# Square roots of the node tiles on VectorE, in steps between the comparisons of a sort

**Trace summary.** The page is one execution under the profiler, slowest core; times in us unless marked ns, Lnnn a source line. Parts: engine busy times, 40 slices in busy tenths (PEclk is TensorE's granted clock), DMA queues, the critical chain, the costliest instruction groups (busy, mean ns, idle before and its releaser), DMA issues.

```text
span 1123.6 us, 19463 instructions
## 1 busy us (share of the span) xinstructions
PE 967.6 (86%) x6859; PEld 888.9 (79%) x6859; DVE 628.5 (56%) x1873; ACT 235.8 (21%) x703; POOL 781.8 (70%) x932
## 2 busy tenths in 40 slices
PE   5999689898998998898999897789887787888886
PEld 4988567797998888898898786689777677777785
DVE  2476423856556655466576235577546656556643
ACT  3655400021221222222122121212101111111111
POOL 4424177677777777777777775676777777777774
PEclk9999855698988988999998897899889999888999
DMA  6311133233333333333333332343333333333332
GB/s 201 115 57 57 51 104 106 87 108 106 112 109 104 113 107 105 114 108 105 112 109 107 111 107 75 97 134 94 110 112 111 110 105 114 112 112 109 111 104 76
DMA packets 61471, 118.03 MB, mean 105 GB/s; under 512 B 13715, under 2 KB 37762, under 8 KB 61378
## 3 DMA queue, kind: packets, MB, share of 16 engines
q0 software_dynamic: 35232, 96.25, 29.1%
q1 hardware_dynamic: 25954, 20.28, 5.8%
q10 hardware_dynamic: 192, 0.27, 0.1%
HBM read 103.88 MB, written 12.88 MB: 104 GB/s over the span
## 4 chain that ended last, share of the span: by engine, by line
POOL 53%; PE 20%; issue 18%; DVE 3%; DMA 3%; SPq 2%; ACT 1%; ACTq 0%; DVEq 0%; POOLq 0%
POOL msgs L622 31%; POOL msgs L639 21%; PE bank L1635 4%; PE bank L1526 3%; PE bank L1518 3%; PE bank L1772 3%; POOL rstd L601 1%; PE bank L1793 1%; PE bank L1655 1%; POOL rstd L608 1%; DMA msg_table<-yrow 1%; PE bank L1708 1%; DMA msgs<-msg_table,gidx 1%; PE bank L1707 1%; PE bank L1783 1%
## 5 line engine op out<-in xcount | busy, mean ns | idle before, releaser
L622 POOL DMA_INDIRECT msgs<-msg_table,gidx x416 | 400.4, 962 | 145.9 <-issue 123.4
L639 POOL DMA_INDIRECT msgs<-g_table,got_i x318 | 307.7, 968 | 97.9 <-issue 92.9
L1635 PE MATMUL bank<-oh,msgs 128*128 128x80 f32 x1664 | 240.8, 307 | 36.9 <-DMA msgs<-msg_table,gidx 36.7
L1635 PEld LDWEIGHTS bank<-oh,msgs 128*128 128x128 f32 x1664 | 231.2, 222 | 46.1 <-DMA msgs<-msg_table,gidx 32.2
L1772 PE MATMUL bank<-oh,msgs 128*128 128x128 f32 x1272 | 176.5, 290 | 63.5 <-DMA msgs<-g_table,got_i 54.2
L1772 PEld LDWEIGHTS bank<-oh,msgs 128*128 128x128 f32 x1272 | 160.7, 201 | 78.2 <-issue 52.8
L1314 DVE TENSOR_SCALAR oh<-bank,got_s,got_w 128x128 f32<-128x128 f32 x318 | 109.2, 402 | 82.2 <-PE bank L1772 82.0
L1159 DVE TENSOR_TENSOR aggT<-aggT,bank 128x160 f32 x52 | 16.6, 319 | 152.8 <-PE bank L1635 152.7
L1308 DVE TENSOR_SCALAR shared<-bank,near_dst 128x128 f32<-128x128 f32 x175 | 60.1, 344 | 61.4 <-PE bank L1783 60.7
L1793 PE MATMUL bank<-e_mem,shared 128*128 128x128 f32 x700 | 88.6, 288 | 3.0 <-DMA shared<-g_table 3.0
L1655 PEld LDWEIGHTS bank<-aggT,ihT 128*128 128x128 f32 x600 | 83.4, 221 | 8.1 <-DVE aggT L1159 5.7
(11 more groups left out here) (278 smaller groups left out, 1209.0 us busy)
## 6 DMA issues: line engine op xcount, KB each, us to landing
msgs<-msg_table,gidx POOLq DMA_INDIRECT x416, 2.7
msg_table<-yrow SPq DMA_DIRECT2D x48, 128.0 KB
msgs<-g_table,got_i POOLq DMA_INDIRECT x318, 2.7
g_table<-aggT SPq DMA_DIRECT2D x25, 128.0 KB
out_dram<-ih_raw SPq DMA_DIRECT2D x12, 256.0 KB, 2.7
xr<-in_x_dram SPq DMA_DIRECT2D x1, 1792.0 KB
xr<-in_x_dram SPq DMA_DIRECT2D x1, 896.0 KB, 5.3
shared<-g_table SPq DMA_DIRECT2D x7, 128.0 KB, 2.3
```

The lines of the kernel that those rows point to most:

```text
L622: pool.indirect_dma_start(msgs[:, b, j, :], None, msg_table, bass.IndirectOffsetOnAxis(ap=gidx[:, t:t + 1], axis=0)).then_inc(s_gathered[b ...
L639: pool.indirect_dma_start(slot_msg[:, 3 * (c % 6) + n, :], None, table, bass.IndirectOffsetOnAxis(ap=got_i[:, t:t + 1], axis=0)).then_inc( ...
L1635: last = pe.matmul(bank[b][:, k * P:k * P + width], msgs[:, b, j, k * P:(k + 1) * P], oh[:, b, j, 0:width], start=(j == 0), stop=(j == GRO ...
```

**Starting point.**

| | before |
|---|---|
| median of 3 runs | 1125.03 us (1124.18 to 1125.65) |
| time of the profiled execution | 1125.38 us |
| its span in the profile | 1123.6 us |
| PE (TensorE) busy | 967.6 us (86%) |
| DVE (VectorE) busy | 628.5 us (56%) |
| ACT (ScalarE) busy | 235.8 us (21%) |
| POOL (GpSimd) busy | 781.8 us (70%) |
| chain that ended last, by engine | POOL 53%, PE 20%, issue 18%, DVE 3%, DMA 3% |

**Task.**

```python
h = relu(layernorm(x))                              # eps 1e-5
msgs = relu(relu(h[src] @ W_rel[r].T + b) @ W_rel[r].T + b)   # r = type of the edge
agg = segment_sum(msgs, dst)
i, f, g, o = split(agg @ W_ih.T + b_ih + b_hh)
hn = sigmoid(o) * tanh(sigmoid(i) * tanh(g))
x = x + mlp3(hn)                                    # three small products
h = relu(layernorm(x))                              # (x - m) / sqrt(v + 1e-5), these are the roots of the change
aggr = segment_sum(edge_weight * h[dst], src) + (1 + eps) * h
h = relu(relu(aggr @ G_W1 + b1) @ G_W2 + b2)
x = x + (h - mean(h)) * scale * rsqrt(var(h) + 1e-10) + offset
```

**Patch.** The root leaves GpSimd. VectorE computes it from a first guess by an integer shift and subtraction on the bits of the number, and three Newton steps of three instructions each, with the factors -1/2 left to the end. The function is a generator of eleven steps, each tied to the one before by the new semaphore `s_guess`. In the first gather loop a batch of comparisons takes one step after each of its eight comparisons; what is left, or all eleven where no batch stands, is done in `finish_scale`, ahead of two last instructions that write `rstd` and `nbias`. GpSimd keeps the roots of the last layer norm (`row_root`).

```diff
@@ -209,6 +209,9 @@
         veps = sb("veps", [P, 2])
         rstd = sb("rstd", [P, 2])
         nbias = sb("nbias", [P, 2])
+        guess = sb("guess", [P, 1])
+        turned = sb("turned", [P, 1])
+        sized = sb("sized", [P, 2])
         hrow = sb("hrow", [P, D])
         hT = sb("hT", [P, KD, P])
         midT = sb("midT", [P, 2, KD, P])
@@ -269,7 +272,7 @@
         s_hn = sem("s_hn"); s_w1 = sem("s_w1"); s_x1 = sem("s_x1"); s_w2 = sem("s_w2"); s_x2 = sem("s_x2")
         s_w3 = sem("s_w3"); s_xr = sem("s_xr"); s_hrow1 = sem("s_hrow1")
         s_tr1 = sem("s_tr1"); s_hT1 = sem("s_hT1"); s_g = sem("s_g"); s_grow = sem("s_grow")
-        s_off = sem("s_off"); s_own = sem("s_own")
+        s_off = sem("s_off"); s_own = sem("s_own"); s_guess = sem("s_guess")
         s_gstored = sem("s_gstored")
 
         s_ofb = sem("s_ofb"); s_count = sem("s_count"); s_before = sem("s_before")
@@ -595,11 +598,6 @@
             for t in range(MID + 14, NT):
                 scale_bias0(t)
 
-            def root(n):
-
-                pool.wait_ge(s_veps, n + 1)
-                pool.tensor_tensor(rstd[:, 1:2], veps[:, 1:2], minus_half[:, 0:1], ALU.pow).then_inc(s_rstd, 1)
-
             def row_root(p):
 
                 pool.wait_ge(l_veps, p + 1)
@@ -626,8 +624,6 @@
                     for b in range(2):
                         pool.wait_ge(s_summed, 2 * i + b + 1)
                         gather(i, b, 0)
-                        if b == 1 and i > LAG:
-                            root(i - LAG - 1)
                         gather(i, b, 1)
 
                 pool.wait_ge(s_got, 1)
@@ -638,9 +634,6 @@
                     for n, t in enumerate(CHUNKS[c][1]):
                         pool.indirect_dma_start(slot_msg[:, 3 * (c % 6) + n, :], None, table,
                                                 bass.IndirectOffsetOnAxis(ap=got_i[:, t:t + 1], axis=0)).then_inc(l_got[c % 6], 16)
-                    for after, w in ((0, NT - 3), (4, NT - 2), (7, NT - 1)):
-                        if c == after:
-                            root(w)
                     for p in range(NPT - 1):
                         if c == ROWS_DONE[p]:
                             if p == 0:
@@ -662,8 +655,6 @@
                     pool.wait_ge(g_summed, g * NT)
                     pool.sem_inc(go_gather, 1)
                     gather_group(msg_table, g_gathered, 0)
-                with pool.Fori(0, NT) as w:
-                    root(w)
                 pool.wait_ge(s_gstored, 16 * NT)
                 with pool.Fori(0, NG) as g:
                     pool.wait_ge(h_staged, g * 16 + 16)
@@ -1175,10 +1166,36 @@
                 dve.tensor_tensor(x_tile(w), x_tile(w), bank[4][:, 0:D], ALU.add).then_inc(s_xr, 1)
                 stats(x_tile(w), w, 1, s_hrow1, w, w + 1)
 
-            def finish_scale(v):
-
-                dve.wait_ge(s_rstd, v + 1)
-                dve.scalar_tensor_tensor(out=nbias[:, 1:2], in0=mv[:, 1, 0:1], scalar=-1.0, in1=rstd[:, 1:2],
+            def root(v):
+
+                y, t, of = guess[:, :], turned[:, :], veps[:, 1:2]
+                dve.wait_ge(s_veps, v + 1)
+                dve.wait_ge(s_hrow1, v)
+                dve.tensor_scalar(sized[:, 0:1], of, 0.25, None, ALU.mult)
+                dve.tensor_scalar(t.bitcast(I32), of.bitcast(I32), 1, None, ALU.logical_shift_right).then_inc(s_guess, 1)
+                yield
+                dve.wait_ge(s_guess, v * 11 + 1)
+                dve.tensor_scalar(sized[:, 1:2], of, 0.0625, None, ALU.mult)
+                dve.tensor_scalar(y.bitcast(I32), t.bitcast(I32), -1.0, 1597463007.0, ALU.mult, ALU.add).then_inc(s_guess, 1)
+                yield
+                for n in range(3):
+                    dve.wait_ge(s_guess, v * 11 + 3 * n + 2)
+                    dve.tensor_tensor(t, y, y, ALU.mult).then_inc(s_guess, 1)
+                    yield
+                    dve.wait_ge(s_guess, v * 11 + 3 * n + 3)
+                    dve.tensor_tensor(t, t, (of, sized[:, 0:1], sized[:, 1:2])[n], ALU.mult).then_inc(s_guess, 1)
+                    yield
+                    dve.wait_ge(s_guess, v * 11 + 3 * n + 4)
+                    dve.scalar_tensor_tensor(out=y, in0=t, scalar=-3.0, in1=y, op0=ALU.add, op1=ALU.mult).then_inc(s_guess, 1)
+                    yield
+
+            def finish_scale(v, steps=None):
+
+                for _ in steps or root(v):
+                    pass
+                dve.wait_ge(s_guess, v * 11 + 11)
+                dve.tensor_scalar(rstd[:, 1:2], guess[:, :], -0.125, None, ALU.mult)
+                dve.scalar_tensor_tensor(out=nbias[:, 1:2], in0=mv[:, 1, 0:1], scalar=0.125, in1=guess[:, :],
                                          op0=ALU.mult, op1=ALU.mult).then_inc(s_nbias, 1)
 
             def own_part(v):
@@ -1227,7 +1244,7 @@
                 step(dve.tensor_tensor(own_col, own_col, is_self[:, :], ALU.mult))
                 step(dve.tensor_tensor(col[:, :], col[:, :], own_col, ALU.add))
 
-            def batch(m):
+            def batch(m, steps=None):
 
                 wait(dve, s_batch, m + 1 - NRING)
                 g, a, b = BATCHES[m]
@@ -1237,7 +1254,10 @@
                     last = dve.scalar_tensor_tensor(out=at_col[m % NRING][:, t - a], in0=ramp[:, 0:WIN].unsqueeze(1).to_broadcast([P, 2, WIN]),
                                                     scalar=col[:, t:t + 1], in1=load[:, :, t:t + 1].to_broadcast([P, 2, WIN]),
                                                     op0=ALU.is_equal, op1=ALU.mult)
-                last.then_inc(s_col, 1)
+                    if t == b - 1:
+                        last.then_inc(s_col, 1)
+                    if steps is not None:
+                        next(steps, None)
 
             def places(q, a, b):
 
@@ -1249,7 +1269,7 @@
 
             made = [0]
 
-            def ahead(i, k):
+            def ahead(i, k, steps=None):
 
                 for b in ranks_at(i, k):
                     lowest_rank(b)
@@ -1265,7 +1285,7 @@
                 for n in range(3):
                     kind, m = item_at(*at) or (None, None)
                     if kind == "batch" and m == made[0] and n < 2:
-                        batch(m)
+                        batch(m, steps)
                         made[0] += 1
                     if kind == "place" and n == 0:
                         places(*m)
@@ -1369,12 +1389,13 @@
                     if w >= 0:
                         cell_c(w)
                         cell_h(w)
-                    ahead(i, 0)
+                    steps = root(v) if v >= 0 else None
+                    ahead(i, 0, steps)
                     add_window(i, 0)
                     if i + 1 < NPAIR:
                         one_hot(i + 1, 0)
                     if v >= 0:
-                        finish_scale(v)
+                        finish_scale(v, steps)
                         own_part(v)
                     ahead(i, 1)
                     if (i, 1) == ROWS_AT:
@@ -1481,7 +1502,6 @@
                         v = sumT[:, :, bass.ds(w * P, P)]
                         dve.tensor_tensor(v, v, bank[1][:, 0:D].rearrange("p (k n) -> p k n", k=KD), ALU.add).then_inc(h_added, 1)
                 dve.wait_ge(s_nbias, NT)
-                dve.wait_ge(s_rstd, NT)
                 for p in range(NPT):
                     row_stats(p)
                     centre(p)
```

**Estimate beforehand.** GpSimd's gathers were taken to set the first gather loop's pace, and TensorE, ScalarE and VectorE the stretch between loops. 1125.0 - 11 + 4.6 = 1118.6 us, put at 1118 us with slightly less lost between; 8 in 10 between 1112 and 1123 us.

**After the run.** Run time went up by 3.2%.

The changed kernel is slower: 1160.57 us median (1158.43 to 1162.62) against 1125.34 us for the kernel before in the same comparison, a ratio of 1.032 (95% interval 1.029 to 1.034). The prediction of 1118 us (1112 to 1123) is missed by far, and on the other side.

What follows compares the result with a forecast made beforehand.

Steps and rivals of the forecast that it cites:

- A root on GpSimd costs 0.5 us: First gather loop: each root adds about 0.5 us to GpSimd's chain; taking out 22 of them gains 11 us.
- The steps would delay the bias by about 0.9 us: First gather loop, VectorE: eight steps hide in a batch of comparisons; the rest delays the bias by about 0.9 us.
- 13 additional instructions a tile: VectorE gets 13 more small instructions for each tile; the dependent ones are worth about 2.7 us if they stand alone.
- Comparisons and waits for TensorE leave room for that, and the chain is not there.: First gather loop: VectorE has room for the bias's delay of about 0.9 us and is not on the chain of waits.
- the stretch that the prediction looked at: 440 to 478 us in the first gather loop, where the prediction read the chain of waits.
- the chain of waits went by GpSimd alone: First gather loop, 440 to 478 us: GpSimd's gathers and their gaps make 98% of the chain, square roots 3.0%.
- 4.6 us were to be lost to two late roots in a row: Between the gather loops: the second root makes the bias about 2.6 us late, the third delays one-hots and transposes about 2 us.
- The way to a slower kernel that was named: Dependent steps cost about twice 0.22 us, late bias holds TensorE every tile, 22 x 0.6 us: 1130 us; slower 0.06.

**Why the prediction was wrong.**

The forecast was a gain, 1118 us; the measured time is 1160.57 us. The main cause of the slower time: VectorE's steps make the bias of the second layer norm late by 1.95 us in a pair of gather groups (6.26 against 4.31 us behind the cell's last product), and the bias lies in a ring that runs once a pair: VectorE's bias, ScalarE's normalized rows, TensorE's transposes and, behind them in its program, its sums, then VectorE's add, statistics and comparisons up to the next bias. GpSimd's gathers hid that ring by only a little. With the same VectorE instructions in another order, the bias ahead of the batch of comparisons, the kernel took 1121.18 us and not 1160.57 us; with the roots put back on GpSimd and VectorE's steps kept it took 1154.88 us. The place of the bias is the cause, not the number of instructions, and not GpSimd.

Step by step:

- A root on GpSimd costs 0.5 us of a gather loop in which GpSimd sets the pace, 22 of them 11 us. Right. With the roots taken away and nothing in their place the kernel took 1113.21 us against 1124.29 us, a ratio of 0.9915.
- The steps would delay the bias by about 0.9 us. Too small by half: it was 1.95 us. The prediction counted only what stands behind the batch of comparisons, and that cost 0.66 us of it. The steps in the batch cost 0.73 us, and the load of the window's base, which no longer runs ahead of the work, 0.56 us; both were put at nothing. (It also counted 13 additional instructions a tile; VectorE has 350 more for 25 tiles, which is 14.)
- "Comparisons and waits for TensorE leave room for that, and the chain is not there." This step failed. Ahead of the bias there was hardly any room: in 14 of the 22 pairs of the kernel before VectorE waited 0.02 us or less at the add of the window that stands there (as at 489.62 us), and in only six did it wait over 1 us (2.70 us at 446.43 us, in the stretch that the prediction looked at). The large waits for TensorE's sums stand behind the bias, and they give no room either: VectorE's late bias makes TensorE's transposes late, these make the sums late that VectorE waits for, and the wait moves along. That the chain of waits went by GpSimd alone told who was last, not by how much. The mean time of a pair was 20.64 us before and is 22.02 us after; if the 1.95 us counted only once, the ring took 22.02 - 1.95 = 20.07 us before, by this estimate 0.6 us less than GpSimd. The estimate takes TensorE's products as equally long in both kernels, and over these tiles they filled 398.9 us before and 400.5 us after. And GpSimd was to become faster by 0.5 us a root in the same change, to about 16 x 1.25 = 20.0 us a pair (20.02 us in the kernel with the roots taken away), so that nothing at all was left to hide behind. The profile before had a sign of it: TensorE waited 16 times, 18.1 us in all, for these normalized rows.
- The prediction gave a late bias no price in the loop; its price is not simply the delay either. With the three last dependent steps left out (two Newton steps) the bias came 0.59 us sooner and the first gather loop ended 18.5 us sooner, 0.84 us a pair. Of this, 22 x 0.59 = 13.0 us are the bias, and 5.4 us match TensorE's products, which filled 395.1 us of the loop there and 400.5 us in the changed kernel. In one place of the changed kernel, where TensorE had waited 4.09 us for normalized rows, its granted clock was 0.56 over 5 us, and products of 1.02 us took 1.83 us; behind a wait of 2.82 us a pair earlier the clock was 1.00. The Trainium skill, "TensorE: Matmul & The Clock Gate", section "Part 1: The HAM clock gate (the "warmup" mystery)", says that the throttled state is the default and activity releases it; by that rule a wait of TensorE can be paid a second time, in slower products, and this trace agrees with the 0.56 and the 1.83 us. No run changed the clock alone, so its part is a sum that fits and was not shown. With the window's base loaded early the bias came 0.3 us sooner and no time came back (1161.06 us). And the clock doesn't explain why the changed kernel's loop is slower than the one before: there the granted clock was 0.91 and 0.90, and the products took 1.6 us more in all.
- Between the two gather loops 4.6 us were to be lost to two late roots in a row. In the trace after it was 8.5 us (61.4 against 52.9 us from the last add of a window to the first product with the dense windows). But the same three roots, in one block each, stood there in the kernel with the bias ahead of the batch (672.7 to 726.8 us, 54.1 us), in the one with all steps in one block behind the one-hots (715.2 to 770.6 us, 55.5 us) and, shorter, in the one with two Newton steps (695.0 to 748.7 us, 53.7 us). So the late roots alone don't make the 8.5 us. In the kernel with all steps in one block behind the one-hots, whose granted clock in the stretch was close to that of the kernel before (0.82 against 0.84), 2.5 us were lost, less than forecast. The rest goes with TensorE's slow clock in that stretch of the kernel after: it was 0.75, the products filled 43.6 us against 39.4 us in the kernel with all steps in one block behind the one-hots, and 24 gate products took 4.53 us that took 2.84 us there and in the kernel with the bias ahead of the batch.
- The way to a slower kernel that was named, that the late bias holds TensorE in every tile, is what happened, but not for the reason given with it: dependent steps were to cost twice 0.22 us, and they start 0.19 us apart. It was sized at 0.6 us a tile and 1130 us; the loop lost 26.8 us, and the 11 us that GpSimd gave up were swallowed besides.

**What to carry to other kernels.**

A chain of waits that goes through one engine alone says who is last, not how far the next ring is behind. Before work is moved off that engine, measure the second ring: take the distance from one event to its successor (here product to bias, bias to transposes, transposes to the next sums) and compare the sum with the pace, and read every wait in it that is short but frequent as a sign that it is close. Work added to an engine with much idle time is free only if it stands behind what others wait for; where it can be put behind, or what they wait for can be put ahead of a long independent batch, the same instructions cost next to nothing: 1121.18 against 1160.57 us.

**What the runs showed of the hardware.**

- An instruction of VectorE on a 128 x 1 column takes 0.15 us, but the next one starts 0.06 us later if it waits for nothing (456.71 and 456.77 us), and 0.19 us later if it waits for the semaphore of the one before (460.62, 460.80, 460.99 us). The Trainium skill, "VectorE: DVE Perf Modes", section "The DRAIN you can't avoid", reports of eight copies in a row, 13.88 us with a semaphore after each as without, that "the semaphore costs nothing extra here". For instructions as small as these the measured 0.19 against 0.06 us decides: a wait on the one before triples their distance.
- The load of a register from memory ahead of an instruction that is addressed by it is hidden as long as VectorE's program can run ahead of its work. With a wait on VectorE's own last step in front of it, 0.56 us of it stood open. Loaded ahead of the batch it left 0.21 us, and without the interleaved waits none.
- The kernel with the bias ahead of the batch spread more from run to run than the kernel before beside it: 1115.41 to 1124.53 us over ten runs, against 1120.46 to 1127.16 us over thirteen. Its profile is of the fastest run, so the positions read from it are on the early side.
